# New places for attention's steps, an earlier transposition of its first input, and rows of maxima sent by ScalarE

## The diff under test

All four column blocks of the first attention input are now transposed before the last gate tile, into four banks, and cut behind the last up tile's matmuls; the steps `fx` are gone. The step `toprow` is gone: ScalarE starts the transfer itself, right after its copy. Most places of attention's steps move by a unit or a few, and the opening and the closing are written in a new order.

```diff
     def x_bank(self, b, k):
         first = not self.second and isinstance(b, int) and b == 0
-        return DOWN + k if first else TR + k % 2
+        return DOWN + k if first or self.leaving(b) else TR + k % 2
+
+    def leaving(self, b):
+        return not self.second and isinstance(b, int) and b == NB
...
     def transpose_x(self, pe, b, k):
         sh = self.sh
-        wait(pe, self.s_lo, self.lo_done(b, k - 2))
+        wait(pe, self.s_lo, self.lo_done(b, min(k - 2, -1) if self.leaving(b) else k - 2))
...
-            last = pe.transpose(sh.ps[:, TR + k % 2, t * P:(t + 1) * P], sh.xa[:, t, k * P:(k + 1) * P], sh.ident[:, :])
+            last = pe.transpose(sh.ps[:, self.x_bank(b, k), t * P:(t + 1) * P], sh.xa[:, t, k * P:(k + 1) * P], sh.ident[:, :])
...
-            if k < passed:
+            if k < min(passed, NK - 1):
                 mm.then_inc(self.s_passed, 1)
...
                 for k in range(early):
-                    act.wait_ge(self.s_passed, k + 1)
+                    if k < NK - 1:
+                        act.wait_ge(self.s_passed, k + 1)
+                    else:
+                        act.wait_ge(self.s_up, (b + 1) * NJ)
                     self.cut_hi(act, b + 1, k)
...
 # places (a few of many; (slot, unit))
-    ("stack", 0, {(0,): (-3, 2), (1,): (-3, 10), (2,): (-1, 0), (3,): (0, 9), (4,): (1, 9), (5,): (2, 1), (6,): (3, 3),
+    ("stack", 0, {(0,): (-3, 2), (1,): (-2, 2), (2,): (-2, 9), (3,): (0, 5), (4,): (1, 9), (5,): (2, 0), (6,): (3, 3),
...
-    ("neg", 8, {(0,): (-1, 1), (1,): (0, 2), (2,): (0, 9), (3,): (2, 0), (4,): (3, 2), (5,): (4, 2), (6,): (4, 10),
-        (7,): (6, 1)}),
+    ("neg", 8, {(0,): (-1, 0), (1,): (0, 1), (2,): (0, 9), (3,): (2, 5), (4,): (2, 9), (5,): (4, 2), (6,): (5, 0),
+        (7,): (6, 2)}),
...
-    ("toprow", 9, {(0,): (-1, 7), (1,): (1, 3), (2,): (1, 8), (3,): (2, 6), (4,): (3, 10), (5,): (4, 6), (6,): (5, 7),
-        (7,): (6, 2)}),
...
 # opening
-        ("constants",), ("lastsign",), ("qk", 0, 0, 0), ("fx", 2), ("fx", 3), ("cut_aw",), ("qk", 0, 0, 1),
-        ("lasttrunc",), ("qk", 0, 0, 2), ("qk", 0, 0, 3), ("qk", 0, 1, 0), ("turn", 0, 0, 0), ("sum", 0, 0), ("turn", 0, 0, 1),
...
-        ("qk", 2, 0, 0), ("av",), ("qk", 2, 0, 1), ("masks",), ("qk", 2, 0, 2), ("qk", 2, 0, 3), ("sum", 1, 1), ("ak",), ("akT",),
-        ("fstore", 3), ("max", 0, 0), ("max", 0, 1), ("ascore", 0), ("max", 0, 2), ("max", 0, 3), ("max", 0, 4), ("max", 0, 5),
...
+        ("lastsign",), ("qk", 0, 0, 0), ("constants",), ("cut_aw",), ("qk", 0, 0, 1), ("lasttrunc",), ("qk", 0, 0, 2),
+        ("sum", 0, 0), ("qk", 0, 0, 3), ("qk", 0, 1, 0), ("turn", 0, 0, 0), ("turn", 0, 0, 1), ("turn", 0, 0, 2),
...
+        ("qk", 2, 0, 0), ("qk", 2, 0, 1), ("sum", 1, 1), ("qk", 2, 0, 2), ("max", 0, 0), ("ak",), ("akT",), ("max", 0, 1),
+        ("qk", 2, 0, 3), ("ascore", 0), ("max", 0, 2), ("max", 0, 3), ("max", 0, 4), ("max", 0, 5), ("max", 0, 6), ("stack", 2),
...
 # SyncE
-            if kind == "toprow":
-                g, = a
-                sp.wait_ge(*short_read(b, "mrow", g))
-                sp.dma_start(q_stack[KROWS:KROWS + 3, g % SLOTS, :, :], top_rows[g % 2][:, :]).then_inc(s_toprow_in[g % 2], 16)
...
 # TensorE
-        f1.inner_pe(pe, NB - 1, 2)
+        f1.inner_pe(pe, NB - 1, NK)
...
 # ScalarE
-        f1.inner_act(act, NB - 1, cut_qkv, False, 2)
+        f1.inner_act(act, NB - 1, cut_qkv, False, NK)
...
                 act.activation(top_rows[g % 2][:, :], short[0:3 * GH, 0:T // 2].bitcast(BF16), ACT.Copy).then_inc(s_short, 1)
+                act.wait_ge(*short_read(b, "mrow", g))
+                act.dma_start(q_stack[KROWS:KROWS + 3, g % SLOTS, :, :], top_rows[g % 2][:, :]).then_inc(s_toprow_in[g % 2], 16)
...
 # VectorE
-        f1.inner_dve(dve, NB - 1, 0, True, False, 2)
+        f1.inner_dve(dve, NB - 1, 0, True, False, NK)
```

More of the change, by code:

```diff
@@ L569 @@
     ("load", 9, {(): (-9, 8)}),
-    ("stats", 8, {(0,): (-8, 6), (1,): (-8, 7), (2,): (-8, 8), (3,): (-8, 10)}),
-    ("rstd", 8, {(0,): (-7, 0), (1,): (-7, 1), (2,): (-7, 4), (3,): (-7, 4)}),
-    ("normal", 8, {(0,): (-7, 7), (1,): (-7, 8), (2,): (-7, 8), (3,): (-7, 10)}),
+    ("stats", 8, {(0,): (-8, 6), (1,): (-8, 7), (2,): (-8, 9), (3,): (-8, 10)}),
+    ("rstd", 8, {(0,): (-7, 0), (1,): (-7, 3), (2,): (-7, 4), (3,): (-7, 5)}),
+    ("normal", 8, {(0,): (-7, 8), (1,): (-7, 8), (2,): (-7, 9), (3,): (-7, 10)}),
@@ L573 @@
     ("xt", 7, {(0,): (-6, 0), (1,): (-6, 3), (2,): (-6, 9), (3,): (-6, 10)}),
     ("xlo", 8, {(0,): (-6, 1), (1,): (-6, 4), (2,): (-6, 9), (3,): (-6, 10)}),
[1 row of a table removed]
[1 row of a table added]
         (0, 1, 1): (-5, 8), (0, 1, 2): (-5, 8), (0, 1, 3): (-5, 9), (1, 0, 0): (-3, 0), (1, 0, 1): (-3, 0), (1, 0, 2): (-3, 0),
[4 rows of a table removed]
[4 rows of a table added]
     ("turn", 7, {(0, 0, 0): (-5, 4), (0, 0, 1): (-5, 6), (0, 0, 2): (-5, 8), (0, 1, 0): (-5, 9), (0, 1, 1): (-5, 9),
[4 rows of a table removed]
-    ("sum", 8, {(0, 0): (-5, 5), (0, 1): (-5, 9), (1, 0): (-3, 5), (1, 1): (-2, 1), (2, 0): (-1, 3), (2, 1): (-1, 10),
-        (3, 0): (1, 9), (3, 1): (2, 5)}),
@@ L588 @@
-    ("hi", 8, {(0,): (-4, 9), (1,): (-2, 8), (2,): (0, 10), (3,): (2, 9)}),
[4 rows of a table added]
+    ("sum", 8, {(0, 0): (-5, 5), (0, 1): (-5, 9), (1, 0): (-3, 5), (1, 1): (-2, 1), (2, 0): (-1, 4), (2, 1): (-1, 10),
+        (3, 0): (1, 9), (3, 1): (1, 10)}),
+    ("hi", 8, {(0,): (-4, 9), (1,): (-2, 8), (2,): (0, 9), (3,): (2, 9)}),
     ("rest", 8, {(0,): (-4, 9), (1,): (-2, 9), (2,): (0, 10), (3,): (2, 10)}),
-    ("mid", 8, {(0,): (-3, 0), (1,): (-2, 10), (2,): (1, 0), (3,): (3, 0)}),
+    ("mid", 8, {(0,): (-4, 10), (1,): (-1, 0), (2,): (1, 0), (3,): (3, 0)}),
@@ L591 @@
     ("low", 8, {(0,): (-3, 0), (1,): (-1, 0), (2,): (1, 1), (3,): (3, 1)}),
     ("ascore", 7, {(0,): (-3, 7), (1,): (-1, 8), (2,): (1, 9), (3,): (3, 10)}),
[L593 to L597, removed]
[2 rows of a table removed]
+    ("asub", 7, {(0,): (-3, 8), (1,): (-1, 9), (2,): (1, 10), (3,): (3, 10)}),
@@ L600 @@
+    ("aexp", 7, {(0,): (-2, 2), (1,): (0, 3), (2,): (1, 10), (3,): (4, 0)}),
+    ("anorm", 7, {(0,): (-2, 6), (1,): (0, 4), (2,): (2, 7), (3,): (4, 4)}),
+    ("amix", 7, {(0,): (-1, 2), (1,): (0, 10), (2,): (3, 2), (3,): (5, 1)}),
+    ("aout", 7, {(0,): (-1, 4), (1,): (1, 1), (2,): (3, 5), (3,): (5, 3)}),
[2 rows of a table added]
         (3, 1): (0, 10), (3, 2): (1, 1), (3, 3): (1, 1)}),
-    ("vcopy", 7, {(0,): (-1, 6), (1,): (0, 8), (2,): (1, 1), (3,): (1, 2)}),
-    ("stack", 0, {(0,): (-3, 2), (1,): (-3, 10), (2,): (-1, 0), (3,): (0, 9), (4,): (1, 9), (5,): (2, 1), (6,): (3, 3),
+    ("vcopy", 7, {(0,): (-1, 6), (1,): (0, 5), (2,): (0, 9), (3,): (1, 2)}),
@@ L603 @@
+    ("stack", 0, {(0,): (-3, 2), (1,): (-2, 2), (2,): (-2, 9), (3,): (0, 5), (4,): (1, 9), (5,): (2, 0), (6,): (3, 3),
         (7,): (4, 6)}),
-    ("neg", 8, {(0,): (-1, 1), (1,): (0, 2), (2,): (0, 9), (3,): (2, 0), (4,): (3, 2), (5,): (4, 2), (6,): (4, 10),
-        (7,): (6, 1)}),
-    ("mrow", 5, {(0,): (-1, 3), (1,): (0, 6), (2,): (1, 3), (3,): (2, 8), (4,): (3, 3), (5,): (4, 4), (6,): (5, 6),
+    ("neg", 8, {(0,): (-1, 0), (1,): (0, 1), (2,): (0, 9), (3,): (2, 5), (4,): (2, 9), (5,): (4, 2), (6,): (5, 0),
+        (7,): (6, 2)}),
@@ L607 @@
+    ("mrow", 5, {(0,): (-1, 3), (1,): (0, 5), (2,): (1, 3), (3,): (2, 8), (4,): (3, 3), (5,): (4, 4), (6,): (5, 6),
         (7,): (6, 6)}),
-    ("toprow", 9, {(0,): (-1, 7), (1,): (1, 3), (2,): (1, 8), (3,): (2, 6), (4,): (3, 10), (5,): (4, 6), (6,): (5, 7),
[4 rows of a table removed]
[3 rows of a table added]
         (5, 0): (5, 10), (5, 1): (5, 10), (5, 2): (6, 2), (5, 3): (6, 2), (6, 0): (6, 8), (6, 1): (6, 10), (6, 2): (7, 3),
         (6, 3): (7, 3), (7, 0): (7, 4), (7, 1): (7, 9), (7, 2): (8, 0), (7, 3): (8, 0)}),
[1 row of a table removed]
-    ("onorm", 5, {(0,): (1, 7), (1,): (2, 6), (2,): (3, 8), (3,): (4, 7), (4,): (5, 4), (5,): (6, 4), (6,): (7, 5),
-        (7,): (8, 2)}),
@@ L618 @@
[L618 to L621, removed]
[1 row of a table added]
+    ("onorm", 5, {(0,): (1, 7), (1,): (2, 6), (2,): (3, 9), (3,): (4, 7), (4,): (5, 4), (5,): (6, 4), (6,): (7, 5),
+        (7,): (8, 4)}),
+    ("yt", 7, {(0,): (6, 0), (1,): (6, 2), (2,): (6, 9), (3,): (8, 8)}),
@@ L622 @@
+    ("ylo", 8, {(0,): (6, 0), (1,): (6, 3), (2,): (7, 0), (3,): (8, 8)}),
+    ("resload", 9, {(0,): (9, 1), (1,): (9, 4), (2,): (10, 10), (3,): (12, 2)}),
+    ("proj", 6, {(0, 0): (10, 1), (0, 1): (10, 3), (0, 2): (10, 4), (0, 3): (10, 5), (1, 0): (10, 5), (1, 1): (10, 7),
         (1, 2): (10, 10), (1, 3): (10, 10), (2, 0): (11, 10), (2, 1): (11, 10), (2, 2): (12, 1), (2, 3): (12, 3),
@@ L674, in opening @@
     return [
-        ("constants",), ("lastsign",), ("qk", 0, 0, 0), ("fx", 2), ("fx", 3), ("cut_aw",), ("qk", 0, 0, 1),
-        ("lasttrunc",), ("qk", 0, 0, 2), ("qk", 0, 0, 3), ("qk", 0, 1, 0), ("turn", 0, 0, 0), ("sum", 0, 0), ("turn", 0, 0, 1),
```

(63 more changed lines are left out.)

## The computation

```python
x = x + 0.5 * ffn(layernorm(x), w_gate, w_up, w_down)     # silu(gate) * up, truncated to int8, down, truncated
x = x + attention(layernorm(x), w_attn, w_proj, adapter_wte, gating)
x = x + 0.5 * ffn(layernorm(x), w_gate, w_up, w_down)
# attention, per batch and head (T = 512, hd = 16)
q, k = rope(q), rope(k)
attn = softmax(where(causal, q @ k.T / sqrt(hd), -inf))
y = attn @ v
y = y + gating[0] * softmax(q @ ak.T / sqrt(C)) @ av      # the adapter's ten keys
return y @ w_proj.T
```

## Baseline

| what | value |
|---|---|
| median of three runs | 1229.24 us (1226.65 to 1229.36) |
| the profiled execution, its time and its span | 1226.68 us, 1224.9 us |
| TensorE matmuls busy | 1173.3 us (96%) |
| VectorE, ScalarE, GpSimd busy | 810.2, 598.2, 355.3 us |
| mean granted TensorE clock | 0.988 |
| 323.78 to 334.05 us: TensorE busy, clock | 8.26 us, 0.83 |
| 375 to 430 us: TensorE busy, clock | 49.26 us, 0.92 |
| 554 to 678 us: TensorE, VectorE, ScalarE busy | 122.80, 100.24, 83.66 us |
| 802 to 860 us: TensorE busy, clock | 50.89 us, 0.97 |
| 860 to 950 us: TensorE busy, clock | 85.55 us, 0.96 |

### Profiler output for the unedited kernel

How to read it: one execution, slowest core, us unless ns; L and a number is a source line. 1 busy time by engine, 2 the same in 40 slices (tenths; PEclk the granted TensorE clock), 3 DMA queues, 4 the chain that set the end, 5 groups by cost and what they waited for, 6 DMA issues and landing times.

```text
span 1224.9 us, 19984 instructions
## 1 busy us (share of the span) xinstructions
PE 1173.3 (96%) x6748; PEld 852.1 (70%) x6748; DVE 810.2 (66%) x2086; ACT 598.2 (49%) x1031; POOL 355.3 (29%) x490
## 2 busy tenths in 40 slices
PE   6999999999997989999999999998899999999997
PEld 5878888888774555656555665554578888888886
DVE  5765655657657887887878777886445555565544
ACT  4533333333522676757676667676654333333332
POOL 5710000002421365535453555366235000000000
PEclk9999999999998999999999999999999999999999
DMA  6502011031122112212121222235033210200101
GB/s 207 168 24 87 1 44 60 0 132 49 34 99 78 62 64 67 91 65 86 71 91 65 81 76 91 66 115 170 14 106 103 77 53 1 103 0 17 52 1 52
DMA packets 55150, 86.46 MB, mean 71 GB/s; under 512 B 6532, under 2 KB 27732, under 8 KB 55060
## 3 DMA queue, kind: packets, MB, share of 16 engines
q1 hardware_dynamic: 54771, 84.79, 20.9%
q10 hardware_dynamic: 288, 0.52, 0.1%
HBM read 47.15 MB, written 12.58 MB: 49 GB/s over the span
## 4 chain that ended last, share of the span: by engine, by line
PE 90%; DVE 3%; ACT 3%; issue 2%; POOL 1%; DMA 1%; ACTq 0%; POOLq 0%; DVEq 0%
PE all_ps L367 13%; PE all_ps L338 13%; PE all_ps L339 13%; PE all_ps L340 13%; PE all_ps L1144 6%; PE all_ps L1129 6%; PE all_ps L1104 5%; PE all_ps L965 5%; PE all_ps L966 5%; PE all_ps L967 5%; PE all_ps L1152 1%; PE all_ps L1090 1%; PE all_ps L1072 1%; PE all_ps L314 1%; ACT inner_probs L1318 1%
## 5 line engine op out<-in xcount | busy, mean ns | idle before, releaser
L1526 DVE CUSTOM_DVE_ANT_0 all_ps<-all_ps,outer_parts_late 128x384 f32<-128x384 f32 (+3 forms) x512 | 241.6, 511 | 65.5 <-PE all_ps L1104 63.9
L338 PE MATMUL all_ps<-all_xT,weights_gate_up 128*128 128x512 f32 (+1 forms) x704 | 276.5, 393 | 0.9 <-DVE all_xT L436 0.9
L339 PE MATMUL all_ps<-all_xT,weights_gate_up 128*128 128x512 f32 (+1 forms) x704 | 275.4, 391 | 0.0
L340 PE MATMUL all_ps<-all_xT,weights_gate_up 128*128 128x512 f32 (+1 forms) x704 | 275.3, 391 | 0.0
L1318 ACT ACTIVATE inner_probs<-all_ps 128x512 f32<-128x512 f32 (+1 forms) x352 | 189.1, 558 | 117.7 <-PE all_ps L1129 112.7
L367 PE MATMUL all_ps<-outer_down,inner_inter 128*128 128x512 f32 (+1 forms) x704 | 167.4, 394 | 0.3 <-ACT small_sign L412 0.3
L456 DVE SCALAR_TENSOR_TENSOR small_prod<-small_sign,small_prod 128x512 f32<-128x512 bf16 (+1 forms) x120 | 92.4, 770 | 101.7 <-ACT small_sign L399 62.4
L338 PEld LDWEIGHTS all_ps<-all_xT,weights_gate_up 128*128 128x128 f32 (+1 forms) x704 | 131.1, 186 | 31.5 <-issue 2.3
L340 PEld LDWEIGHTS all_ps<-all_xT,weights_gate_up 128*128 128x128 f32 (+1 forms) x704 | 131.2, 186 | 29.9
L339 PEld LDWEIGHTS all_ps<-all_xT,weights_gate_up 128*128 128x128 f32 (+1 forms) x704 | 131.2, 186 | 29.4
L367 PEld LDWEIGHTS all_ps<-outer_down,inner_inter 128*128 128x128 f32 (+1 forms) x704 | 130.5, 188 | 27.2 <-ACT small_sign L412 0.5
(11 more groups left out here) (131 smaller groups left out, 1728.6 us busy)
## 6 DMA issues: line engine op xcount, KB each, us to landing
weights_stacks<-weights_parts SPq DMA_DIRECT2D x384, 64.0 KB
staging_raw<-in_w_gate_up SPq DMA_DIRECT2D x17, 512.0 KB, 3.6
h<-all_res SPq DMA_DIRECT2D x32, 256.0 KB, 2.1
all_xa<-h SPq DMA_DIRECT2D x8, 1024.0 KB, 5.8
all_res<-h SPq DMA_DIRECT2D x32, 256.0 KB, 2.8
staging_raw<-in_w_downT SPq DMA_DIRECT2D x20, 256.0 KB, 3.2
all_res<-in_x SPq DMA_DIRECT2D x16, 256.0 KB, 3.3
out_y<-all_res SPq DMA_DIRECT2D x16, 256.0 KB, 2.1
```

The source lines that it names most:

```text
L338: pe.matmul(out, hi, xT[:, HI, k, :], start=(k == 0), stop=False)
L339: pe.matmul(out, hi, xT[:, LO, k, :], start=False, stop=False)
L340: mm = pe.matmul(out, lo, xT[:, HI, k, :], start=False, stop=(k == NK - 1))
L1526: ins = dve.tensor_tensor_reduce(scores, scores, late[:, T - m:T], 1.0, -3e38, ALU.add, ALU.max, top[:, g % 2, t, h:h + 1])
```

## Expected

TensorE was taken to bound the kernel, busy 1173.3 of 1224.9 us. 1229.2 - 2 - 1.5 - 3.5 + 2 = 1224.2, less half a microsecond to two for the clock, gave 1222.8 us, range 1215 to 1231.

## On the chip

Run time went up by 0.65%.

The kernel after took 1235.88 us (median of four runs, 1233.3 to 1236.4). The kernel before, run beside it, took 1228.19 us. The ratio is 1.0065, with a 95% interval of 1.0044 to 1.0086. The forecast was 1222.8 us, in a range of 1215 to 1231, so the time went the other way and left the range.

What follows compares the result with a forecast made beforehand.

Steps and rivals of the forecast that it cites:

- the term for those issues: All of attention: 32 ScalarE issues of about 0.75 us, 24 us in all, mostly hidden; about 2 us of TensorE waits return.
- the prediction's one sentence on how it could end on the other side: Attention: ScalarE's issues delay exponentials 0.3 us or more per group, closing gets a gap; 1233 us, slower given 0.14.
- the late send: Last batch: TensorE waits 4.47 us for a row of maxima; ScalarE issues it some microseconds earlier, 3.5 us won.
- the handover: Feed-forward to attention: column blocks transposed and cut earlier shorten TensorE's gap; 2 us won of 3.8.
- the rest of the opening: Later in attention's opening: two waits of 2.0 and 1.8 us get other matmuls ahead of them; 1.5 us won.
- the places: Other moved places of attention's steps: they shift work on full stretches; nothing counted.

## Afterwards

### Why the prediction was wrong

**The main cause.** The kernel became slower, 1235.9 us against 1228.2, because ScalarE starts the 32 transfers of rows of maxima. Each takes 0.86 us of ScalarE (0.73 us of issue and 0.13 us around it), between a copy and the work behind it, exponentials that TensorE waits for among it. With the send alone put back to SyncE and everything else new, the kernel took 1225.2 us, 0.25% less than the kernel before in the same session, and a full batch of attention took 123.93 us. With ScalarE's send the same batch takes 126.72 us, and from the first to the 29th of the 32 rows the kernel after loses 9.3 us against it, and 8.1 us to the last. On the kernel before, the change of the sender alone gave a ratio of 1.0044 (1.0020 to 1.0069) and a batch of 125.62 us; its ten times lie apart, five at 1226.3 to 1228.3 us at a mean clock of 0.993 and five at 1233.8 to 1237.2 us at 0.984 or 0.985, and what sets the clock was not traced. That ScalarE's time alone is enough for such a loss was shown by a kernel in which SyncE sent as before and ScalarE ran 1.00 us of unused copies in each group: its batch grew from 123.94 to 126.52 us, and it took 0.92% more time than the kernel before.

**The step that failed** is the term for those issues. The prediction counted 24 us of ScalarE's time, rightly, and then said that most of it hides, because ScalarE is busy only 83.7 us of 124 and the scores have two banks; it let 2 us return. Measured, 2.8 us return in each full batch, about 11 us over attention's four batches by an estimate, 0.33 us a group (9.3 us over 28 groups) times 32. The size of it was in the same profile. TensorE was busy 122.8 of 124 us, so it had about 1.2 us of idle time a batch to absorb anything; in the kernel after it is idle 3.4 of 126.7 us. And ScalarE's idle time was no reserve in one piece. Over the whole kernel before, 112.7 us of it lay in 127 waits for TensorE's scores, 0.9 us each on average:

```profile
ACT inner_probs L1318 <- PE all_ps L1129: 112.7, 127, 5.7
```

What an issue does to such a chain, in the kernel after, from the timelines of ScalarE and TensorE:

```profile
653.66 0.59 ACT L1308 ACTIVATE small_top_rows<-all_ps 12x512 bf16<-12x512 bf16 x1 [0.99 <-PE all_ps L1113]
654.27 0.73 ACTq L1310 DMA_DIRECT2D weights_stacks<-small_top_rows  x1
655.11 0.60 ACT L1278 ACTIVATE outer_v<-all_ps 128x512 f32<-128x512 f32 x1 [0.86 <-ACT small_top_rows L1308]
655.60 1.57 ACT L1317 ACTIVATE inner_probs<-all_ps 128x384 f32<-128x384 f32 x3
...
656.14 0.39 PE L1128 MATMUL all_ps<-weights_stacks 99*128 99x256 bf16 x2 [1.15 <-ACT inner_probs L1317]
```

Copy and issue take ScalarE from 653.66 to 655.00 us, another step's copy comes first, and the exponentials, three of them back to back, start only at 655.60 us; TensorE waits 1.15 us for one of them. An average share of busy time says nothing of that. The first half of the prediction's one sentence on how it could end on the other side, 0.3 us or more lost in every group, is what happened: 2.78 us over eight groups is 0.35 us a group. The second half, a gap that the new order opens in the closing, came in part, a wait of 1.98 us that is told below.

The Trainium skill, DMA: Bandwidth & Descriptors, section "Issuing engines are not separate DMA queues", says that starting transfers on several engines saves only the time that a sequencer takes to start them, which is usually small beside the transfer. The trace agrees on what moved, 0.73 to 0.77 us of issue from one sequencer to another (one issue of the 32 took 1.38 us). Beside a transfer it was small here too: 0.75 of the 3.60 us from the late transfer's issue to its landing in the kernel before. What it cost the kernel was not small, as it went to an engine that TensorE waits for.

**Right in its mechanism, half given back: the late send.** The prediction saw that TensorE waited 4.47 us in the last batch for a row of maxima that SyncE issued behind its stack transfers (twelve in 8.94 us, of which it saw the last nine), and counted 3.5 us for it. The wait went, and the lag fell by 5.5 us from one group to the next. One group later 4.4 us of it had returned: SyncE's next twelve stack transfers take 9.22 us to issue, and TensorE waited 1.98 us for them, besides 0.75 us for an exponential just before; how the rest divides was not traced. At the last row 2.4 us were left of the gain. With only the sender changed and all places old, 5.6 us were left there, and TensorE waited 0.69 us for the same stack transfers. So the 3.5 us were there to be won, and what returned came with the rest of the change and not with the send; which of the new places does it was not tried.

Letting ScalarE send this one row and SyncE the others gave no gain that can be told from zero: the ratio was 0.9994 (0.9977 to 1.0011), and TensorE waited 3.36 us for the next group's row, which stood behind SyncE's next block. In these traces the gain stays only where the later rows leave SyncE too.

**Right in its mechanism, its size within the noise: the handover.** The prediction counted 2 us for the four column blocks that are now transposed and cut earlier, and said that part of the gap returns before the second projection because VectorE multiplies later. The gap went from 2.01 to 1.07 us and is ended by that multiply. The change of the handover alone gave a ratio of 0.9987 (0.9971 to 1.0003), 1.6 us, which cannot be told from zero. The clock was 1.00 in the 10 us around it where it had been 0.83; all four traces with the new handover show that, but so does one of the four with the old, behind the same gap of 2.01 us. The prediction took another 0.5 to 2 us off for the clock: the mean clock did rise, from 0.988 to 0.992, and no run shows what that alone was worth.

**Missed: the rest of the opening.** The prediction counted 1.5 us for two waits of 2.0 and 1.8 us; they became 1.5 and 2.0 us, and other waits grew (that for `small_av` from 0.9 to 1.6 us). What the new opening does shows where SyncE sends and the handover is new in both kernels: they make the first copy of a row within 0.1 us of each other, and by the 13th the one with the new opening and the new places is 3.1 us later. As full batches take the same time in both, this is the opening's loss, or that of the first groups. Which move in it costs this was not tried. By the last copy the difference is 0.5 us, so the end of attention wins most of it back, and the two kernels take 1225.2 and 1225.0 us. Each of these traces is one execution.

**Missed: the places.** The prediction gave the other moved places no time at all. Without the send that holds for a full batch (123.93 against 123.94 us). With the send it does not: the same 0.86 us costs 1.68 us a batch on the old places and 2.79 us on the new, and the unused copies of 1.00 us cost 2.58 and 3.46 us. The two parts of the change are not additive. One thing in the traces fits this. On the old places ScalarE stood idle for 1.03 or 1.04 us right behind its copy in two of the eight groups of a full batch, and with the send alone that gap was the same, so the issue cost nothing there. On the new places, with SyncE sending, the idle time behind the copy is at most 0.34 us. That this is the whole reason was not tested, and which of the moved steps makes ScalarE's delays dearer stays open. TensorE's idle time for exponentials, 11.6 us against 6.9 us with the old places, shows through which wait.

### What to carry to other kernels

Before an issue of a transfer is moved to an engine that computes, ask what waits for that engine right behind the issue, and how much idle time the bounding engine has there (here 1.2 us in a batch); the engine's average busy share does not answer it. When one wait for a transfer is seen, read the issuing queue for the whole stretch: a block of issues that makes one row late can make the next one late too, as it did here (4.47 us at one group became 3.36 us at the next). A schedule tuned for one distribution of work over the engines has to be measured again with each part of a change put back, as parts that gain a little can hide behind one that loses: here all the rest together won 0.25% once the send was put back.

### What was not expected of the hardware

An issue of one 12 KB transfer held ScalarE for 0.73 us as a rule, and once for 1.38 or 1.64 us in three of the kernels, longer than its copy of the same row (0.59 us), and with the gaps around it 0.86 us passed between the copy and the next instruction, so this small send costs as much of ScalarE as one and a half such copies. Twelve stack transfers of 64 KB held SyncE for 8.96 to 9.22 us in the kernel after, about 0.75 us each: here the time of an issue hardly differs between 12 and 64 KB.
